# State-space scan with its input made by TensorE, and a routed expert loop in lots of four

**Profiler page.** One profiled execution on the slowest core, in us unless ns is written; L12 is line 12 of the kernel. 1 busy time (PEld: TensorE's weight loads), 2 busy tenths in 40 slices (PEclk: granted clock), 3 DMA queues, 4 the chain that ended last, 5 costly groups with the idle time before them and its releaser, 6 DMA issues. The chain is left out here.

```text
span 2248.8 us, 34041 instructions
## 1 busy us (share of the span) xinstructions
PE 1901.5 (85%) x11478; PEld 1459.0 (65%) x11478; DVE 939.3 (42%) x2265; ACT 846.9 (38%) x2237; POOL 192.9 (9%) x232
## 2 busy tenths in 40 slices
PE   6765665777777784999999999999999999999778
PEld 5442112466777663687877868686877778787667
DVE  3434996500000025535445453635445454536321
ACT  2213221100000022736456474747455464737010
POOL 0000442111111122000000000000000000000000
PEclk9776666867776686999999999999999999999867
DMA  4342221544444430000000000000000000000311
GB/s 138 156 195 59 56 56 32 142 112 124 126 119 122 119 90 23 2 1 0 0 0 1 0 0 1 0 1 0 0 0 1 0 1 0 0 1 0 84 44 49
DMA packets 64338, 104.29 MB, mean 46 GB/s; under 512 B 7334, under 2 KB 44478, under 8 KB 62718
## 3 DMA queue, kind: packets, MB, share of 16 engines
q1 hardware_dynamic: 57630, 95.51, 15.0%
q0 software_dynamic: 2368, 5.16, 0.9%
q10 hardware_dynamic: 4256, 2.80, 0.5%
HBM read 80.87 MB, written 22.60 MB: 46 GB/s over the span
## 5 line engine op out<-in xcount | busy, mean ns | idle before, releaser
L1467 ACT ACTIVATE en_prob<-ps,en_neg_max 128x256 f32<-128x256 f32 x576 | 265.5, 473 | 166.5 <-DVE en_neg_max L1551 166.5
L1376 PE MATMUL ps<-en_wr,en_big 128*128 128x192 f32 x1728 | 289.2, 327 | 0.0
L1376 PEld LDWEIGHTS ps<-en_wr,en_big 128*128 128x128 f32 x1728 | 279.9, 190 | 9.2 <-issue 9.2
L1551 DVE TENSOR_REDUCE en_neg_max<-ps 128x2 f32<-128x512 f32 x288 | 185.4, 685 | 213.9 <-PE ps L1341 213.9
L960 PE MATMUL ps<-moe_rowsT,moe_w_gu 96*116 96x96 f32 x1216 | 191.9, 339 | 90.7 <-DMA moe_w_gu<-in_moe_w_gu 85.6
L960 PEld LDWEIGHTS ps<-moe_rowsT,moe_w_gu 96*116 96x116 f32 x1216 | 185.1, 250 | 96.7 <-issue 88.0
L1307 PE MATMUL ps<-en_g_hi,en_w_s 128*128 128x512 f32 (+1 forms) x792 | 214.6, 380 | 11.7 <-ACT en_g_hi L1438 10.8
L1559 DVE TENSOR_SCALAR en_prob<-en_prob,en_row_sum 128x256 f32<-128x256 f32 x576 | 177.4, 350 | 22.2
L1341 PE MATMUL ps<-en_k,en_q 64*128 64x256 f32 x1152 | 171.6, 403 | 3.6 <-ACT en_prob L1467 2.6
L1492 ACT COPY en_probT<-ps 128x512 f32<-128x512 f32 x288 | 158.5, 619 | 0.0
L1366 PE MATMUL ps<-en_prob,en_qn 128*64 128x256 f32 x1152 | 156.1, 392 | 0.0
(11 more groups left out here) (302 smaller groups left out, 2459.6 us busy)
## 6 DMA issues: line engine op xcount, KB each, us to landing
moe_w_gu<-in_moe_w_gu SPq DMA_DIRECT2D x38, 696.0 KB, 9.6
y_of_slot<-tok_zeros SPq DMA_DIRECT2D x12, 1542.0 KB
en_big<-in_moe_w_d SPq DMA_DIRECT2D x38, 348.0 KB
sw_w<-in_sw_w SPq DMA_DIRECT2D x16, 576.0 KB, 4.4
patches<-in_patches SPq DMA_DIRECT2D x4, 1024.0 KB, 7.2
mb_b_all<-bc_rows SPq DMA_DIRECT2D x16, 256.0 KB, 3.6
mb_c_all<-bc_rows SPq DMA_DIRECT2D x16, 256.0 KB, 4.2
y_of_slot<-moe_y ACTq DMA_DIRECT2D x38, 72.0 KB, 6.0
```

The source lines that it names most:

```text
L1376: return pe.matmul(ps[:, 2 + t, 0:D], lhsT=src[:, c, t * P:(t + 1) * P], rhs=wr[:, lot, c, :], start=start, stop=stop)
L1467: last = act.activation(prob[u][:, i, :], ps[:, 2 + r, i * SEQ:(i + 1) * SEQ], ACT.Exp, bias=neg_max[:, u, i:i + 1], accum_out=row_sum[:, ...
L1551: dve.tensor_reduce(neg_max[:, (2 * w + r) % 6, :], ps[:, 2 + r, :].rearrange("p (i m) -> p i m", i=TB), axis=AX.X, op=ALU.max, negate=Tru ...
```

**Starting point.**

| what | value |
| --- | --- |
| time, median of 3 runs (lowest to highest) | 2245.2 us (2241.38 to 2249.99) |
| profiled execution, its time / its span | 2250.53 us / 2248.8 us |
| busy, share of the span | PE 85%, PEld 65%, DVE 42%, ACT 38%, POOL 9% |
| PE, 500 to 600 us (expert loop) | 72.75 us busy of 100, granted clock 0.70, DMA share 0.47, 126 GB/s |
| PE, 260 to 280 us (scan) | 11.82 us busy of 20, granted clock 0.61; DVE 19.18 of 20, POOL 10.33, ACT 5.18 |
| energy stage, 900 to 920 us | PE 20.00 us busy of 20, granted clock 1.00 |
| up products of the expert loop (page) | 1216 matmul instructions, 32 for each group: 38 groups, 19 pairs |

**Reference program.**

```python
# state-space layer: 512 steps in all (2 sequences of 256), 384 channels, N = 16 states
dA = jnp.exp(dt[..., None] * A)
dBu = dt[..., None] * Bm[:, :, None, :] * xc[..., None]
def step(h, inputs):
    a_t, b_t, c_t = inputs
    h = a_t * h + b_t
    return (h, jnp.einsum('bdn,bn->bd', h, c_t))
_, ys = jax.lax.scan(step, h0, (dA, dBu, Cm))          # time first
y = ys + D_param * xc
...
# experts: E = 128, K = 6 of them for each token, CAP = 192 rows each, I = 464
topk_idx = jax.lax.top_k(scores_for_choice, K)[1]
xb = x[token_buf].reshape(E, CAP, H)
gu = jnp.einsum('ech,ehf->ecf', xb, W_gate_up)
g, u = jnp.split(gu, 2, axis=-1)
inter = jax.nn.silu(g) * u
yb = jnp.einsum('eci,eih->ech', inter, W_down)
yb = yb * w_buf.reshape(E, CAP, 1)
routed = jnp.zeros((T, H), x.dtype).at[token_buf].add(yb.reshape(E * CAP, H))
shared = jax.nn.silu(x @ Wsg) * (x @ Wsu) @ Wsd
return routed + shared
```

**Change tried.** In the state-space stage TensorE makes dt*x*B: dt*x is transposed once, and for each state ScalarE scales the identity by that state's column of B, so that a product of four 128 x 128 blocks per channel tile puts dt*x*B in one of four PSUM banks, from where VectorE scans. The product of state and C moves from GpSimd to VectorE, B is no longer spread by DMA, and the loops are unrolled. In the expert stage a group holds up to 128 rows (128 and 64 for an expert's two), the loop takes four groups a turn, and there are four buffers for the weights, rows and results; SyncE's order is up 0, up 1, down 0, up 2, down 1, up 3, down 2, down 3, and each down load is split into 112 and 4 partitions. The results are scattered by indirect DMAs of GpSimd into a table by (choice, token) of 3,200 rows; GpSimd issues the four gathers of the next lot, then the four scatters, each after the one before it has landed. The 24 gathers behind the loop become six plain loads, and the 12 stores that cleared the old table become one.

```diff
-SLOTS = 96
-GROUPS = NE * CAP // SLOTS
+SLOTS = 128
+HALVES = (SLOTS, CAP - SLOTS)
+GROUPS = NE * len(HALVES)
+LOT = 4
 SPARE = GROUPS
-CLEARS = 12
-CLEAR_COLS = (GROUPS + 1) * SLOTS * D // P // CLEARS
+PAIR_ROWS = TOP * NT + SLOTS
...
-    lot = (GROUPS + 1) * SLOTS // CLEARS
-    for n in range(CLEARS):
-        sp.dma_start(s.y_of_slot[n * lot:(n + 1) * lot, :].rearrange("r d -> (r d)").rearrange("(p n) -> p n", p=P),
-                     zeros[:, :]).then_inc(cleared, 16)
+    sp.dma_start(s.y_of_pair.rearrange("r d -> (r d)").rearrange("(p n) -> p n", p=P), zeros[:, :]).then_inc(cleared, 16)
...
-                sp.dma_start(bc_dram, dbc[R:R + 2 * NS, :]).then_inc(bc_stored, 16)
-                sp.wait_ge(bc_stored, 16)
-
-                with sp.Fori(0, NS // BC_SLOTS) as i:
-                    for k in range(BC_SLOTS):
-                        sp.wait_ge(b_free, i * BC_SLOTS + k + 1)
-                        sp.wait_ge(c_free, i * BC_SLOTS + k + 1)
-                        sp.dma_start(b_all[:, k, :], bc_dram[bass.ds(i * BC_SLOTS + k, 1), :].broadcast_to((P, NT))).then_inc(bc_in[k], 16)
-                        sp.dma_start(c_all[:, k, :], bc_dram[bass.ds(i * BC_SLOTS + k + NS, 1), :].broadcast_to((P, NT))).then_inc(bc_in[k], 16)
+                sp.dma_start(c_dram, dbc[R + NS:R + 2 * NS, :]).then_inc(c_stored, 16)
+                sp.wait_ge(c_stored, 16)
+                for n in range(NS):
+                    if n >= C_SLOTS:
+                        sp.wait_ge(out_ready, (n - C_SLOTS + 1) * MC)
+                    sp.dma_start(c_all[:, n % C_SLOTS, :], c_dram[n:n + 1, :].broadcast_to((P, NT))).then_inc(c_in[n % C_SLOTS], 16)
...
-                pool.sem_inc(c_free, BC_SLOTS)
-                with pool.Fori(0, NS // BC_SLOTS) as i:
-                    for k in range(BC_SLOTS):
-                        n = i * BC_SLOTS + k
-                        pool.wait_ge(bc_in[k], i * 32 + 32)
-                        for c in range(MC):
-                            pool.wait_ge(state_ready, n * MC + c + 1)
-                            pool.wait_ge(out_summed, n * MC + c + 1)
-                            pool.tensor_tensor(out_n[:, k % 2, c, :], state[:, k % 2, c, :], c_all[:, k, :], ALU.mult).then_inc(out_ready, 1)
-                            pool.wait_ge(out_ready, n * MC + c + 1)
-                        pool.sem_inc(c_free, 1)
...
+                for c in range(MC):
+                    pe.wait_ge(dtx_ready, c + 1)
+                    for t in range(T):
+                        last = pe.transpose(ps[:, 2 + c, t * P:(t + 1) * P], dtx[:, c, t * P:(t + 1) * P], s.ident[:, :])
+                    last.then_inc(dtx_transposed, 1)
+                pe.wait_ge(dtxT_ready, MC)
+
+                def make_drive(j):
+                    n, c = divmod(j, MC)
+                    if c == 0:
+                        pe.wait_ge(diag_ready, n + 1)
+                    if j >= DRIVE_BANKS:
+                        pe.wait_ge(state_ready, j - DRIVE_BANKS + 1)
+                    for t in range(T):
+                        last = pe.matmul(ps[:, j % DRIVE_BANKS, t * P:(t + 1) * P], lhsT=dtxT[:, t, c, :], rhs=b_diag[:, n % 2, t, :],
+                                         start=True, stop=True)
+                    last.then_inc(drive_ready, 1)
+
+                for j in range(DRIVE_BANKS):
+                    make_drive(j)
+                for j in range(NS * MC):
+                    pe.wait_ge(out_ready, j + 1)
+                    pe.matmul(ps[:, 5 + j % MC, :], lhsT=s.ident[:, :], rhs=out_n[:, j // MC % 2, j % MC, :], start=False, stop=False,
+                              skip_group_check=True).then_inc(out_summed, 1)
+                    if j + DRIVE_BANKS < NS * MC:
+                        make_drive(j + DRIVE_BANKS)
...
-                dve.drain()
-                dve.sem_inc(decay_free, 2)
-                dve.sem_inc(b_free, BC_SLOTS)
-                with dve.Fori(0, NS // BC_SLOTS) as i:
-                    for k in range(BC_SLOTS):
-                        n = i * BC_SLOTS + k
-                        dve.wait_ge(bc_in[k], i * 32 + 32)
-                        for c in range(MC):
-                            last = dve.tensor_tensor(drive[:, c, :], dtx[:, c, :], b_all[:, k, :], ALU.mult)
-                        last.then_inc(b_free, 1)
-                        dve.drain()
-                        dve.wait_ge(c_free, n + BC_SLOTS - 1)
-                        for c in range(MC):
-                            dve.wait_ge(decay_ready, n * MC + c + 1)
-                            for b in range(BATCH):
-                                seq = slice(b * SEQ, (b + 1) * SEQ)
-                                last = dve.tensor_tensor_scan(state[:, k % 2, c, seq], decay[:, k % 2, c, seq], drive[:, c, seq],
-                                                              0.0, ALU.mult, ALU.add)
-                            last.then_inc(state_ready, 1)
-                        dve.drain()
-                        dve.sem_inc(decay_free, 1)
-                dve.wait_ge(out_summed, (NS + 2) * MC)
+                for c in range(MC):
+                    dve.wait_ge(dtx_transposed, c + 1)
+                    dve.tensor_copy(dtxT[:, :, c, :], ps[:, 2 + c, :].rearrange("p (t n) -> p t n", t=T)).then_inc(dtxT_ready, 1)
+                for n in range(NS):
+                    for c in range(MC):
+                        dve.wait_ge(decay_ready, n * MC + c + 1)
+                        dve.wait_ge(drive_ready, n * MC + c + 1)
+                        for b in range(BATCH):
+                            seq = slice(b * SEQ, (b + 1) * SEQ)
+                            last = dve.tensor_tensor_scan(state[:, n % 2, c, seq], decay[:, n % 2, c, seq],
+                                                          ps[:, (n * MC + c) % DRIVE_BANKS, seq], 0.0, ALU.mult, ALU.add)
+                        last.then_inc(state_ready, 1)
+                    dve.wait_ge(c_in[n % C_SLOTS], n // C_SLOTS * 16 + 16)
+                    for c in range(MC):
+                        dve.wait_ge(state_ready, n * MC + c + 1)
+                        if n >= 2:
+                            dve.wait_ge(out_summed, (n - 2) * MC + c + 1)
+                        dve.tensor_tensor(out_n[:, n % 2, c, :], state[:, n % 2, c, :], c_all[:, n % C_SLOTS, :], ALU.mult).then_inc(out_ready, 1)
+                dve.wait_ge(out_summed, NS * MC)
...
+                act.wait_ge(dbcT_ready, 1)
+                for n in range(NS):
+                    if n >= 2:
+                        act.wait_ge(drive_ready, (n - 1) * MC)
+                    for t in range(T):
+                        last = act.activation(b_diag[:, n % 2, t, :], s.ident[:, :], ACT.Identity, scale=dbcT[:, t, R + n:R + n + 1])
+                    last.then_inc(diag_ready, 1)
+                    for c in range(MC):
+                        if n >= 2:
+                            act.wait_ge(state_ready, (n - 2) * MC + c + 1)
+                        act.activation(decay[:, n % 2, c, :], dt[:, c, :], ACT.Exp, scale=a_log[:, c, n:n + 1]).then_inc(decay_ready, 1)
...
+        w_room = nc.alloc_sbuf_tensor_at("moe_w_room", [P, DJ * 3 * EM], fp32, offset=next_weights.w_s_at)
+        up_size = DC * 2 * NI
+        w_gu = [w_room[0:DK, k * up_size:(k + 1) * up_size].rearrange("p (c f) -> p c f", c=DC) for k in range(LOT - 1)]
+        w_gu.append(sb("moe_w_gu", [DK, DC, 2 * NI]))
+        w_d = [next_weights.spare[0:IK, k * IN_ * D:(k + 1) * IN_ * D].rearrange("p (m d) -> p m d", m=IN_) for k in range(LOT - 1)]
+        w_d.append(w_room[0:IK, (LOT - 1) * up_size:(LOT - 1) * up_size + IN_ * D].rearrange("p (m d) -> p m d", m=IN_))
+        act_g = [sb(f"moe_act_g{k}", [IK, IN_, SLOTS]) for k in range(2)]
+        row_at = [sb(f"moe_row_at{k}", [SLOTS, 1], u32) for k in range(LOT)]
+        put_at = [sb(f"moe_put_at{k}", [SLOTS, 1], u32) for k in range(LOT)]
+
+        reuse = tok_here[:, :, :, :].rearrange("p k t n -> p (k t n)")
+        sizes = (IN_ * SLOTS, DC * SLOTS, D, D)
+        starts = [LOT * sum(sizes[:i]) for i in range(len(sizes))]
+
+        def reused(i, k):
+            return reuse[:, starts[i] + k * sizes[i]:starts[i] + (k + 1) * sizes[i]]
+
+        hidT = [reused(0, k)[0:IK, :].rearrange("p (m n) -> p m n", m=IN_) for k in range(LOT)]
+        rowsT = [reused(1, k)[0:DK, :].rearrange("p (c n) -> p c n", c=DC) for k in range(LOT)]
+        rows = [reused(2, k) for k in range(LOT)]
+        y = [reused(3, k) for k in range(LOT)]
...
-                with sp.Fori(0, sp.value_load(n_pairs[0:1, 0:1], min_val=1, max_val=GROUPS // 2)) as i:
-                    for k in range(2):
-                        e = sp.value_load(list_e[0:1, bass.ds(2 * i + k, 1)], min_val=0, max_val=NE - 1)
+                n = sp.value_load(n_lots[0:1, 0:1], min_val=1, max_val=GROUPS // LOT)
+                with sp.Fori(0, n) as i:
+                    def load_up(k, e):
```

(194 more changed lines are left out.)

128 lines of the change are left out of this document (45 added, 83 removed).

**Outcome.** Run time went down by 7.3%.

The changed kernel takes 2083.24 us (2079.25 to 2083.84) against 2247.03 us before: ratio 0.927, 95% interval 0.9247 to 0.9293. Its profiled execution took 2083.55 us, with a span of 2081.8 us; the span of before was 2248.8 us.

The account below looks back on a forecast made before the run. The prediction took GpSimd's serial chain of gathers and scatters as the expert loop's likeliest bound. Its terms (45 us loop, 6 behind it, 10 scan) add up to about 2184 us; it forecast 2165, 8 times in 10 between 2095 and 2225.

Parts of the forecast that it names:

- the middle of its loop range: Expert loop: 9 or 10 lots at 34 us give 305 to 345 us, a gain of 25 to 65 us.
- 6 behind the loop: Behind the expert loop: the plain loads save about 6 us.
- 10 in the scan: Scan: only gaps and the slowdown beside GpSimd can go, about 0.7 us x 16, some 10 us less.
- more if scatters land sooner: Expert loop: the gain would exceed 25 to 65 us if scatters landed sooner than the assumed 5 to 6 us.
- this wait would go and the clock rise: Expert loop: the second up product's 4.5 to 5.2 us wait per pair should go, TensorE's clock rising with its busy share.
- four weight buffers: Expert loop: they let every load start about a lot ahead, so the wait for weights should go.
- GpSimd's serial chain of four gathers and four scatters: Expert loop: this chain, not TensorE, is the likeliest bound, at 34 us a lot.
- TensorE's own part of a lot: Expert loop: up, down and transposes give some 28 us a lot, as an estimate, against 38 for two pairs.
- the size of that chain: Expert loop, GpSimd: 8 us for four gathers plus 4 x 6.5 for scatters, 34 us a lot.
- What the prediction feared: Scan: TensorE at the lower clock makes a state 10.9 us, 30 us more; with late scatters, about 2300 us. Slower: 0.07.

**Why the prediction was wrong in size, and right in its main mechanism.**

The forecast was 2165 us (2095 to 2225), the kernel took 2083 us: the direction was right, the gain twice the one forecast. The terms of the prediction (45 us from the middle of its loop range, 6 behind the loop, 10 in the scan) add up to about 2184 us, so the figure given lay some 20 us below its own sum, towards "more if scatters land sooner".

- **Main cause of the outcome.** The expert loop fell from 368 to 250 us. Before, TensorE waited 85.6 us for weights whose loads stood behind another wait in SyncE's program, and ran at a granted clock of 0.69; after, no up product waits for weights and the clock is 0.86, so that TensorE's idle time fell from 92 to 40 us and its busy time from 277 to 210, for 36 groups instead of 38. The prediction said that this wait would go and the clock rise. It gave the credit to four weight buffers. With only two up-weight buffers under the new issue order the weights were still not waited for (5.8 us in all), so a depth of four in these buffers is not what removed the wait. The trace points to the new order of the loads: before, an up load was issued 4.0 us after its buffer came free, behind a wait for a down product, and such waits took up to 12.3 us; after, SyncE waits at most 0.8 us for a down product. The order alone was not tried, and four down-weight buffers were there in every run after the change.
- **The new bound was named rightly.** The prediction held GpSimd's serial chain of four gathers and four scatters, not TensorE, to be the likeliest bound. With one more product of 1.27 us ahead of each scatter the loop grew by 55 us; with the scatters left out the kernel took 2023 us and a lot 20.8 us instead of 27.8, with TensorE busy throughout. The loop took 193 us there, so the scatters, and the waits that they bring, still cost the changed kernel 250 - 193 = 57 us. TensorE's own part of a lot had been put at some 28 us, as an estimate; that the measured lot has nearly this length is chance, since TensorE needs only 20.8 when it does not wait.
- **First failed step: the size of that chain.** A lot was put at 34 us: 8 for four gathers and 6.5 for each scatter, because a gather of before landed 6.3 us after issue and a scatter was taken to do about the same. The gathers cost GpSimd 8.4 us, as forecast; a scatter costs it about 5 (4.3 to 6.9 in one turn), and a lot takes 27.8. The gathers of before ran beside weight loads, at a DMA share of 0.47 in their loop. In the changed kernel most scatters fall where SyncE loads little, and land after 2.6 us (median). That it is the moment and not the kind of transfer is seen with two up-weight buffers, where the gathers landed after 2.7 us and the scatters after 4.9. Together with 9 lots, where 9 or 10 were assumed, the loop came out 9.5 x 34 - 250 = 73 us shorter than the middle of the forecast.
- **Second failed step: the scan.** About 10 us were forecast, since the change "swaps one multiply for another" and only gaps and a slowdown beside GpSimd, together 0.7 us a state, could go. It saved 50.6 us. A state's six scans fell from 5.64 to 3.67 us and its three multiplies from 2.96 to 1.87: the slowdown beside GpSimd alone was 3 us. The trace of before showed it. The first three multiplies of the stage, ahead of GpSimd's first product, take 1.90 us, later ones 2.96:

```profile
220.50 1.90 DVE L634 TENSOR_TENSOR mb_drive<-mb_dtx,mb_b_all 128x512 f32<-128x512 f32 x3 [5.46 <-DMA mb_c_all<-bc_rows]
...
228.44 2.96 DVE L634 TENSOR_TENSOR mb_drive<-mb_dtx,mb_b_all 128x512 f32<-128x512 f32 x3
```

  And of 96 scans 64 took at most 0.69 us and 32 took 1.68: in each state two scans and a multiply were held about 1 us, each until one of GpSimd's three products had ended. Two runs separate the causes. With dt*x*B made by VectorE in SBUF and GpSimd idle, six scans took 3.59 us; with dt*x*B in PSUM and GpSimd multiplying, 3.78. Only two SBUF operands together with GpSimd at work cost 5.64. The Trainium skill says the same in "SBUF — State Buffer", section Who interferes with whom: a VectorE instruction with two SBUF inputs contends with a GpSimd instruction that reads SBUF, and one with at most one SBUF input, outside the two-port modes, does not. The four numbers for the scans agree with it.
- **What the prediction feared did not come.** TensorE was to stretch the scan to 10.9 us a state at the lower clock. With the new products it was busy for 57 of 60 us from 240 to 300 us, and the granted clock there was 1.00, where it was 0.67 before with 36 of 60 us busy; VectorE waited 0.40 us a state for it.
- **Small terms.** The plain loads behind the loop were put at 6 us; the stretch behind the loop became 5.4 us shorter. A cost of 7 us ahead of the loop was not foreseen: the products that make the index table take 19.7 us instead of 11.8.

One point of the change was no gain: moving the product with C from GpSimd to VectorE. With it back on GpSimd, and the rest as changed, the kernel took 2068.65 us (ratio 0.9206, against 0.927). Once dt*x*B lies in PSUM, GpSimd no longer slows the scans, and TensorE sets 5.26 us a state.

**What to carry to other kernels.**

Where a neighbour may slow an engine's instructions, look at the shortest and the longest of a group and not at its mean: here two thirds of the scans ran at full speed beside the others, which were held, and the difference is the price to put into the sum before moving the neighbour. In this case a second operand in PSUM freed VectorE's scans from GpSimd as well as an idle GpSimd did, and left GpSimd usable. When a wait for loads goes, ask which serial chain is next (here gathers and scatters that wait for each other on GpSimd), and price each of its transfers by a row taken under the DMA load that it will meet: the same kinds landed after 2.6 or 5.6 us, and changed places when the weight loads moved.

**What the hardware showed that was not expected.**

The products that make the index table, 96 instructions with 128 columns moving, come in pairs with weights of 128 and of 64 columns in turn after the change, where all had 96 before. The lines of their source after, and before (duration ns min/median/max, first and last start us):

```profile
L1002 PE MATMUL ps<-moe_onehot,moe_tok_here x96: 272/323/583, 382.0 to 401.4; 128*128 128x128 f32 x48, 128*64 128x128 f32 x48
```

```profile
L942 PE MATMUL ps<-moe_onehot,moe_tok_here x96: 272/273/529, 433.0 to 444.5; 128*96 128x128 f32 x96
```

They take 205 ns on average from one to the next instead of 122, at granted clocks that are alike (0.87 and 1.00 in the two parts of the stretch after, 0.82 and 1.00 before). The Trainium skill states in "TensorEngine Tiling (Array Packing)", section Tiling Modes, that changing the tiling mode drains TensorE; that this is the cause here was not tried. It can hardly be the whole cause: from 390 us on, two products in a row with the same 128 columns are 214 ns apart and two with the same 64 are 160, where the step from one width to the other takes 202 to 205.

In two of the runs (two up-weight buffers, and the longer GpSimd chain) the same products, ahead of every edit, ran at half the clock although TensorE was busy all the time, and the loop began some 12 us later. From the windows of the first of them:

```profile
380.00:390.00 10.00, 10.00 (x30) 5.38 (x27) 6.04 (x23) 0.00 (x0) 0.00 (x0) 0.50 0.00 0
390.00:400.00 10.00, 10.00 (x31) 5.83 (x30) 0.00 (x0) 0.00 (x0) 0.00 (x0) 0.50 0.73 180
```

Why the clock stayed at 1.2 GHz there and rose to 2.4 in the other runs is open. So a difference of 10 us between two of these kernels has to be looked up in the stretch that it is put down to; the loops above were compared by their own boundaries for that reason.
